# Loads at the stage entries of a routed-FFN, attention, routed-FFN block: another order and another queue

### Which function is being tuned?

```python
def ffn(x, Wr, W1, W2):                      # 8 experts, hidden size 1024, top 2
    probs = softmax(x @ Wr); topk_probs, topk_experts = top_k(probs, 2)
    cap = ceil(t * 2 * 1.25 / 8)             # the best `cap` tokens of each expert
    for e in range(8):
        gate = sum(where(topk_experts == e, topk_probs, 0))
        g, idx = top_k(gate, cap)
        y = y.at[idx].add(g[:, None] * (relu(x[idx] @ W1[e]) @ W2[e]))
    return y
def attention(x, Wqkv, bqkv, Wout, bout, Wg, bg):   # 16 heads of 16
    q, k, v = split(x @ Wqkv + bqkv)
    local = softmax(q k^T / 4 where |i - j| <= 64) v
    glob = softmax(q k[:64]^T / 4) v[:64]
    gate = sigmoid(x @ Wg + bg)
    return ((1 - gate) * local + gate * glob) @ Wout + bout
x = x + 0.5 * ffn(layernorm(x)); x = x + attention(layernorm(x)); x = x + 0.5 * ffn(layernorm(x))
```

### What was edited?

Router 2 issues the loads of the output weights and of the router's weights behind the first load of attention rows. The FFN's transposes are issued by ScalarE, behind a tile's ReLUs, in place of SyncE. In FFN 2 the entries of tile 3 are read ahead of the tails' stores, and ScalarE writes the outputs of tile 0 behind the ReLUs of tile 1. QKV's weights have a buffer that exists during FFN 1 also, and are loaded there by SyncE behind the loop over the full tiles. In attention the first span's gate is loaded behind the first span's values.

```diff
@@ router_phase, second router
                     load_attention(g)
-                    load(g)
-                    if g == 1:
+                    if g == 0:
                         load_projection(sp, 0)
                         sp.dma_start(wr[:, :, :], ...).then_inc(wr_in, 16)
+                    load(g)
@@ ffn_phase, SyncE
-            def turn_tokens(i, b, n):
-                sp.wait_ge(split[b], i + 1)
-                ...
             def tile(n, i, b):
...
                 load_entries(entry[b], n, entry_in[b], start)
-                if follows(n, 3):
+                if follows(n, 3) and (spare_rows or not isinstance(n, int) or n > 0):
                     sp.wait_ge(normal[1 - b], i + b + 1)
                     sp.nop(nofuse=True)
                     load_entries(wanted[1 - b], n + 3, wanted_in[1 - b], later)
-                if follows(n, 2):
-                    turn_tokens(i + 1, b, n)
...
                 rows = load_tails(sp, range(EXPERTS))
-            turn_tokens(0, 0, None)
+            sp.wait_ge(normal[0], 1)
             load_entries(wanted[0], 2, wanted_in[0])
-            turn_tokens(0, 1, None)
             if not spare_rows:
+                sp.wait_ge(normal[1], 1)
+                sp.nop(nofuse=True)
+                load_entries(wanted[1], 3, wanted_in[1])
                 sp.wait_ge(tail_ready, 1)
...
+            def load_held():
+                sp.dma_start(held["w32"][:, :, 0:3 * D], weights["wqkv"]...).then_inc(held["w_in"], 16)
+                sp.dma_start(held["w32"][:, :, 3 * D:3 * D + 1], weights["wg"]...).then_inc(held["w_in"], 16)
+            tile_loop(sp, tile, load_held if held is not None else None)
@@ ffn_phase, ScalarE
+            def turn_tokens(i, b):
+                act.wait_ge(split[b], i + 1)
+                act.nop(nofuse=True)
+                for h in two:
+                    act.dma_start_transpose(xT[b]..., parts[b][:, h, :, :]...).then_inc(turned[b], 16)
@@ in tile(n, i, b), behind the four ReLUs
+                if follows(n, 2):
+                    turn_tokens(i + 1, b)
+                if spare_rows or not isinstance(n, int) or n > 1:
+                    outputs(i, b)
+                elif n == 1:
+                    outputs(0, 0)
+                    outputs(0, 1)
+
+            def outputs(i, b):
                 act.wait_ge(summed[b], i + 1)
                 act.wait_ge(entry_in[b], 16 * i + 16)
...
             for b in two:
                 for h in two:
                     normalise(0, b, h)
+                turn_tokens(0, b)
@@ qkv_phase, ScalarE
-            act.dma_start(w32[:, :, 0:3 * D], weights["wqkv"]...).then_inc(w_in, 16)
-            act.dma_start(w32[:, :, 3 * D:NG], weights["wg"]...).then_inc(w_in, 16)
-            act.wait_ge(w_in, 80)
+            act.wait_ge(held["w_in"], 32)
             for lo, hi, scale in W_COLUMNS:
                 ins = act.activation(w[:, 0, :, lo:hi], w32[:, :, lo:hi], ACT.Copy, scale=scale)
             ins.then_inc(w_hi, 1)
+            act.wait_ge(w_in, 48)
@@ attention_phase, SyncE
             load_values(0, 0)
+            load_gate(0, 0)
             sp.wait_ge(k_cleared, 2)
             load_keys(0, 1)
             sp.wait_ge(q_cleared[1], 1)
             load_queries(sp, 0, 1)
             load_values(0, 1)
-            for b in two:
-                load_gate(0, b)
+            load_gate(0, 1)
```

More of the change, by code:

```diff
@@ L921, in _, with ffn_phase @@
                 sp.wait_ge(entries_out, 16)
-def ffn_phase(nc, ctx, c, scratch, which, x_src, acc_d):
+def ffn_phase(nc, ctx, c, scratch, which, x_src, acc_d, weights=None, held=None):
     m = Memory(nc, ctx, f"ffn{which}")
@@ L1040, in _ @@
                 rows = load_tails(sp, range(EXPERTS))
-            turn_tokens(0, 0, None)
+            sp.wait_ge(normal[0], 1)
             load_entries(wanted[0], 2, wanted_in[0])
-            turn_tokens(0, 1, None)
             if not spare_rows:
+                sp.wait_ge(normal[1], 1)
+                sp.nop(nofuse=True)
+                load_entries(wanted[1], 3, wanted_in[1])
                 sp.wait_ge(tail_ready, 1)
-                sp.wait_ge(wanted_in[0], 32)
+                for b in two:
+                    sp.wait_ge(wanted_in[b], 32)
                 for e in range(EXPERTS):
@@ L1049, in _ @@
                 sp.wait_ge(tail_out, 16 * EXPERTS)
-            tile_loop(sp, tile)
+            def load_held():
+                sp.dma_start(held["w32"][:, :, 0:3 * D],
+                             weights["wqkv"].rearrange("(k p) n -> p k n", p=P)).then_inc(held["w_in"], 16)
+                sp.dma_start(held["w32"][:, :, 3 * D:3 * D + 1], weights["wg"].rearrange("(k p) n -> p k n", p=P),
+                             allow_slow_non_contiguous=True).then_inc(held["w_in"], 16)
+            tile_loop(sp, tile, load_held if held is not None else None)
         @block.gpsimd
@@ L1158, in _ @@
         def _(act):
+            def turn_tokens(i, b):
+                act.wait_ge(split[b], i + 1)
+                act.nop(nofuse=True)
+                for h in two:
+                    act.dma_start_transpose(
+                        xT[b][:, :, :, h * P:(h + 1) * P].rearrange("p a k n -> p (a k) n"),
+                        parts[b][:, h, :, :].rearrange("p a d -> p (a d)")).then_inc(turned[b], 16)
             def normalise(i, b, h):
@@ L1252, in _, with held_weights, qkv_phase @@
             tile_loop(dve, tile)
-def qkv_phase(nc, ctx, c, scratch, weights, spent):
+def held_weights(nc, ctx, lasting):
+    m = Memory(nc, ctx, "held")
+    return dict(w32=m.sb("w32", [P, KD, 3 * D + 1]), w_in=lasting.enter_context(nc.semaphore("held_w_in")))
+def qkv_phase(nc, ctx, c, scratch, weights, held, spent):
     m = Memory(nc, ctx, "qkv")
@@ L1272, in qkv_phase @@
     shift = [m.sb(f"shift{b}", [P, GROUP]) for b in two]
-    w32 = m.sb("w32", [P, KD, NG])
+    w32 = held["w32"]
     w = m.sb("w", [P, 2, KD, NG + 1], FP16)
@@ L1395, in _ @@
         def _(act):
-            act.dma_start(w32[:, :, 0:3 * D], weights["wqkv"].rearrange("(k p) n -> p k n", p=P)).then_inc(w_in, 16)
-            act.dma_start(w32[:, :, 3 * D:NG], weights["wg"].rearrange("(k p) n -> p k n", p=P),
-                          allow_slow_non_contiguous=True).then_inc(w_in, 16)
-            act.wait_ge(w_in, 80)
+            act.wait_ge(held["w_in"], 32)
             for lo, hi, scale in W_COLUMNS:
@@ L1524, in weights_low @@
                 ins.then_inc(w_lo, 1)
+                dve.wait_ge(w_in, 48)
                 first = Chain(dve, chain)
@@ L2112, in macaron @@
         phase(capacity_phase, c, scratch, 1)
[L2113 to L2117, removed]
+        with ExitStack() as hold:
+            held = held_weights(nc, hold, ctx)
+            phase(ffn_phase, c, scratch, 1, x_rows, scratch["acc1"], weights, held)
+            used = list(Memory.semaphores)
+            Memory.semaphores.clear()
+            Memory.part = second
+            phase(qkv_phase, c, scratch, weights, held, used)
         first.close()
```

### What did one profiled run look like?

The page is one execution under the profiler, slowest core; times in us unless marked ns, Lnnn a source line. Parts: engine busy times, 40 slices in busy tenths (PEclk is TensorE's granted clock), DMA queues, the critical chain, the costliest instruction groups (busy, mean ns, idle before and its releaser), DMA issues. The chain is left out here.

```text
span 2880.3 us, 86837 instructions
## 1 busy us (share of the span) xinstructions
PE 2541.6 (88%) x26699; PEld 2160.5 (75%) x26700; DVE 1702.2 (59%) x4722; ACT 1597.8 (55%) x3504; POOL 1697.8 (59%) x1910
## 2 busy tenths in 40 slices
PE   6659999999998994888888888878849999999998
PEld 5438888888887553777777777746637888888887
DVE  7853333333333784999999999958833333333332
ACT  6734333444443563889898898846713433344443
POOL 6754445445454453888888888846735445445554
PEclk9659999999999997999999999989969999999999
DMA  9624444444444796444444444326514444444444
GB/s 260 221 58 74 77 77 73 75 77 76 75 77 72 186 227 135 95 94 93 99 96 98 96 95 101 85 94 205 171 35 76 76 77 76 73 75 77 75 77 70
DMA packets 583168, 291.65 MB, mean 101 GB/s; under 512 B 404360, under 2 KB 560650, under 8 KB 582796
## 3 DMA queue, kind: packets, MB, share of 16 engines
q1 hardware_dynamic: 510656, 208.20, 30.7%
q0 software_dynamic: 60992, 73.45, 16.7%
q10 hardware_dynamic: 11404, 8.66, 1.0%
HBM read 162.84 MB, written 98.97 MB: 91 GB/s over the span
## 5 line engine op out<-in xcount | busy, mean ns | idle before, releaser
L1210 DVE SCALAR_TENSOR_TENSOR ffn_hT<-ffn_psH,ffn_hT 128x512 f16<-128x512 f32 x544 | 375.8, 691 | 886.1 <-ACT ffn_hT L1172 886.1
L1118 PE MATMUL ffn_psH<-ffn_xT,const_w 128*128 128x256 f16 x6528 | 740.1, 274 | 10.4 <-DMA ffn_xT<-ffn_parts 10.4
L1132 PE MATMUL ffn_psY<-const_w,ffn_hT 128*128 x6528 | 737.9, 273 | 8.1 <-DVE ffn_hT L1210 8.0
L1118 PEld LDWEIGHTS ffn_psH<-ffn_xT,const_w 128*128 x6528 | 641.1, 98 | 87.9 <-issue 11.4
L1132 PEld LDWEIGHTS ffn_psY<-const_w,ffn_hT 128*128 128x128 f16 x6528 | 639.5, 98 | 84.3 <-issue 9.5
L1181 ACT ACTIVATE ffn_y<-ffn_psY,ffn_entry 128x256 f32<-128x256 f32 x272 | 114.2, 471 | 651.7 <-PE ffn_psY L1132 638.1
L1172 ACT ACTIVATE ffn_hT<-ffn_psH 128x512 f16<-128x512 f32 x544 | 324.4, 597 | 219.5 <-PE ffn_psH L1118 215.3
L1954 ACT ACTIVATE att_prob<-att_psS,att_shift 128x192 f32<-128x192 f32 x1024 | 347.9, 423 | 82.3 <-DVE att_probG L2018 80.6
L1740 POOL TENSOR_TENSOR att_probT<-att_prob,att_probT 128x512 f16<-128x512 f32 x320 | 371.1, 1160 | 25.6
L422 POOL DMA_INDIRECT scratch_list<-route_entry,route_slot_i x256 | 246.0, 961 | 107.2 <-issue 88.3
L1890 PE MATMUL att_psT<-const_ident,att_prob 128*128 128x128 f32 x1536 | 264.1, 286 | 47.2 <-DVE att_probT L2025 41.5
(11 more groups left out here) (203 smaller groups left out, 4114.1 us busy)
## 6 DMA issues: line engine op xcount, KB each, us to landing
att_k<-scratch_ks SPq DMA_DIRECT2D x192, 96.0 KB
route_w<-in_L_ffn_W SPq DMA_DIRECT2D x16, 1024.0 KB, 7.1
att_v<-scratch_vs SPq DMA_DIRECT2D x32, 408.0 KB, 3.3
scratch_vs<-qkv_vrow SPq DMA_DIRECT2D x16, 544.0 KB, 8.1
att_v<-scratch_vs SPq DMA_DIRECT2D x32, 272.0 KB, 3.8
att_v<-scratch_vs SPq DMA_DIRECT2D x64, 136.0 KB, 3.6
route_x<-in_L_attn_hidden_states SPq DMA_DIRECT2D x16, 512.0 KB, 8.8
scratch_acc<-in_L_attn_hidden_states SPq DMA_DIRECT2D x16, 512.0 KB
```

Of the source, the lines that this page charges most:

```text
L1118: ins = pe.matmul(psH[f2][:, f * SLOTS:(f + 1) * SLOTS], w1[:, wh, k * FFN + col:k * FFN + col + P], xT[b][:, xh, k, :], start=(k == 0 and ...
L1132: ins = pe.matmul(psY[b][:, h * D:(h + 1) * D], hT[b][hh][:, f, h * P:(h + 1) * P], w2[:, wh, f * D:(f + 1) * D], start=(f == 0 and (wh, h ...
L1210: dve.scalar_tensor_tensor(hT[b][1][:, 2 * f2:2 * f2 + 2, :].rearrange("p f n -> p (f n)"), psH[f2][:, :], 0.0, hT[b][0][:, 2 * f2:2 * f2 ...
```

### What were the times without the change?

| what | value |
|---|---|
| time, median of 3 runs | 2879.56 us (2878.16 to 2884.45) |
| the profiled execution: its own time, its span | 2882.03 us, 2880.3 us |
| TensorE, VectorE, ScalarE, GpSimd busy | 88%, 59%, 55%, 59% of the span |
| FFN 1, 230 to 937 us: TensorE busy, granted clock | 693.10 of 707 us, 0.99 |
| QKV, 953 to 1115 us: share of the DMA engines | 0.90 |
| attention, 1146 to 1895 us: VectorE busy, TensorE busy | 721.10 and 649.75 of 749 us |
| router 2, 1915 to 2123 us: TensorE, VectorE, GpSimd busy | 149.84, 150.79, 124.96 of 208 us |
| entry of FFN 2, 2123 to 2175 us: TensorE busy, granted clock | 37.17 of 52 us, 0.79 |
| FFN 2, 2175 to 2880 us: TensorE busy, granted clock | 691.29 of 705 us, 0.99 |
| issue of a tile's two transposes on SyncE's queue, at 2182.47 us | 3.41 us |
| FFN, ScalarE's wait for a tile's second matmul (both FFNs together, 272 instructions) | 638.1 us |

### Did it help?

New time over old: 0.993, so faster.

| kernel | median, us | ratio to the kernel before | 95% interval |
|---|---|---|---|
| before (4 runs) | 2880.1 | 1 | |
| changed (4 runs) | 2859.82 (2858.77 to 2862.55) | 0.993 | 0.9915 to 0.9945 |

That is 20.3 us less (by the interval 15.8 to 24.5). The profiled execution of the changed kernel took 2862.55 us with a span of 2860.7 us. All ratios compare fast executions alone, which leaves out one execution of 6053.02 us among the eleven of the kernel with the changed FFN alone.

A forecast was written before the change was run, and what follows sets the result against it. The FFNs were taken as bound by TensorE, attention by VectorE; the change acts on waits at four stage entries. 9 + 6 + 4 + 2 = 21 us off 2879.6 gives 2858.5 us, with 2851 to 2869 holding it 8 times in 10.

The forecast's parts named there:

- the second FFN's entry: Second FFN's first tiles: moved outputs and tile 3's early read remove 8 us of TensorE idling, 7 kept; earlier start 2; together 9.
- The gate: Attention's entry: VectorE, the limit, waits 7.2 us for the first gate behind the second span's loads; issued sooner, 6 us less.
- The output weights of the second router: Second router's entry: issued ahead of three of four loads, they land some 5 us sooner; 4 us count, the chain starts earlier.
- QKV's weights: QKV's entry: first tokens shared the queues with the weights; without them they land perhaps 2 us sooner.
- a later wait: Second FFN: GpSimd's scatter of tile 0 starts behind the tails, tile 4's gather behind that; returns some, 7 of 8 us kept.
- The earlier first transpose: Second FFN's start: first turn starts at 2134.91 behind the tails' loads, though the split was done at 2132.92; 2 us.
- The steady tiles: Steady FFN tiles: no change; two transposes cost ScalarE's queue about 3.4 us a tile, less than its wait for the second matmul.
- Its rival: FFN tiles: issues delay ScalarE's ReLUs, TensorE waits 0.3 us in each of 136 tiles, 41 us more, about 2899; slower 0.05.

### Why was the prediction right in the sum, and wrong in its largest term?

The kernel went from 2880.1 to 2859.82 us, 20.3 us less, where 21 us less and 2858.5 us had been forecast. Three of the four terms held by their mechanism. The largest, the second FFN's entry, was forecast at 9 us and gave 3.5, and the total came out near because the three others together measured 18.1 us in place of 12. That these errors cancelled is luck.

**The main cause of the gain is transfers that no longer end a wait at four stage entries, attention's gate first of all.** Each part was run alone:

- The gate: 6 us forecast, as its load stood behind all the loads of the second span. With only this load moved the kernel took 7.8 us less (4.9 to 10.4); VectorE's wait of 7.2 us for it disappeared, and no part came back. The step held: VectorE is the limit of attention (721 of 749 us busy), so a wait of VectorE there is time.
- The output weights of the second router: 4 us forecast, as ScalarE and then TensorE waited for them. With only their loads moved the kernel took 6.6 us less (4.0 to 9.5), and the first projection came 4.8 us sooner after the stage's start (10.07 us for a mean of 14.91). It held; all that was gained at the entry stayed, as the whole chain of the router starts from it.
- QKV's weights: 2 us forecast, as the first tokens shared the entry with them. With only these loaded during the first FFN the kernel took 3.7 us less (1.2 to 6.3), 2.5 of it by the length of the entry; VectorE started on the tokens 3.95 us after their load was issued, in place of 6.3 to 6.5. It held.
- The second FFN: 9 us forecast, 7 for an idle time of 8 us in tile 1 and 2 for an earlier first transpose. With only the FFN changed the kernel took 3.5 us less (0.9 to 6.3). **This is the step that failed.** The prediction named a later wait (GpSimd's scatter of tile 0 starts behind the stores of the tails, the last tiles of the lists, and tile 4's gather behind that) and sized it at 1 us without a row; it gave back 8 us. Tile 1 to tile 2 fell from 21.0 to 11.4 us, tile 2 to tile 3 rose from 10.5 to 18.4. The rows needed were in the trace of before: a tile's two scatters hold GpSimd some 3.5 us, its two gathers 2.3 more, and ScalarE's next ReLU waits behind the normalisation of what was gathered. With tile 4's entries read sooner and its gather put ahead of the scatter, tile 2 to tile 3 fell to 10.48 us from 17.85 and the changed kernel became 4.6 us faster still (2850.39 against 2854.95 us on one chip). So the idle time was moved by one tile, not removed. The prediction also laid the late scatter to the tails' stores alone. In the changed kernel's trace the outputs that the scatter adds were written at 2147.09 us, directly behind ScalarE's 3.65 us of issuing tile 3's transposes, while the entry list behind the tails' stores had been issued at 2141.72. No run put the outputs ahead of these transposes, so their share of the 8 us stays open.
- The earlier first transpose, a part of these 9: 2 us forecast, 1.5 to 2.1 measured from the stage's start to tile 0, and 1.1 more in tile 0.
- The steady tiles: no change forecast, and none found: in the second FFN every step from tile 4 to the last is 10.48 us in the kernel before and with the transposes issued by ScalarE. The prediction took 3.4 us for issuing a tile's two transposes, from one row; the median is 2.5 us on either queue. Its rival, that these issues delay ScalarE's ReLUs by 0.3 us in every tile, which gave 2899 us, fell. One thing was missed: at the last tile nothing follows to hide the issues, and the last outputs start 1.2 us later.

Summed by the stretches that they act in, the parts alone give 6.8 (the gate) + 4.8 (the output weights) + 2.5 (QKV's weights) + 3.2 (the FFN) = 17.3 us, within the 15.8 to 24.5 us measured for all together. By the kernels' times they give 7.8 + 6.6 + 3.7 + 3.5 = 21.6 us, near the 20.3 us measured. The first three lie above their forecasts of 6, 4 and 2 us, but each of their intervals reaches down to its forecast, so that excess is not shown for any one of them. The 4 us between the two sums are not explained: QKV behind its entry alone took 154.0 to 160.3 us in four traces of kernels that left QKV unchanged.

The Trainium skill ("DMA: Bandwidth & Descriptors", section "Issuing engines are not separate DMA queues") says that starting DMAs on several engines at once saves only the time the sequencer takes to start them, "which is usually small relative to the DMA itself". The steady tiles do not speak against the first half: they are 10.48 us with the transposes on either queue, though TensorE sets that step. A single gate transfer agrees with the second half: its issue took some 0.65 us, and VectorE used the gate 2.9 us after the first issue began. A row of issues is not small in this case, and there the measurement decides: SyncE issued the second span's 35 loads for 20.5 us ahead of the gate.

### What carries over to other kernels?

At a stage's entry look for the transfer that the limiting engine waits for, and read from the issue queue what stands ahead of it; a small transfer that is needed early belongs ahead of the bulk that is needed late. When a wait is taken away, follow each engine's program one or two tiles further with the durations of the rows, and price the wait that comes next before counting the gain: here 8 of 9.5 us came back. Price terms of a few microseconds by the stretch that they act in, in more than one trace where there is one, as a single pair of traces carries chance of that size.

### What did the runs show of the hardware?

- One transfer of attention's loads holds its issuing queue 0.4 to 0.7 us (16 loads of queries 8.86 us), and a tile's two transposes 2.5 to 4.1 us (median 2.5), on ScalarE's queue as on SyncE's.
- The first 12 matmuls of QKV took 4.68 us in the kernel before and 4.97 with the gate alone moved. TensorE had stood 3.65 and 3.36 us just before the transposes ahead of them, and the granted clock was 0.59 and 0.55 (most of the stretch at the lower level, 1.2 GHz), then 1.00 (2.4 GHz). In the six other traces, with QKV's weights early or late, TensorE had stood 3.00 us or less there, the clock was 1.00 and they took 2.76 us.
- What the slow start costs the stage is not shown. With QKV unchanged, its rest behind the entry took 160.3 and 155.2 us with the slow start and 154.0 and 154.4 with the fast one, but the changed kernel, with the fast one, took 157.0 and 155.0. In the kernel before, the DMA engines' share there is 0.91.
- QKV behind its entry took 153.3 to 160.3 us over seven kernels and eight traces, and the list entries 162.0 to 165.1 us, whatever was edited.
